# The last expert's rows in a table of their own, with the earlier experts' sums made while it runs

## The chip, the cores and the metric

The kernel runs on one core of one Trainium2 chip. The metric is the time of one execution in microseconds, measured on the device; a profiled execution has a span beside it, from the first to the last instruction of the program.

## The reference, cut to what matters

The reference is a tower of three blocks over 2 x 1024 tokens of 128 features: a token embedding with five experts, a two-layer state-space scan, and a mixture of eight experts. Only the third is touched.

```python
h = tok(x)                                   # embedding, 5 experts
h = h + attn(layernorm(h))                   # two scan layers
h = h + moe(layernorm(h))                    # 8 experts, two per token

def moe(xf):                                 # N = 2048 tokens, d = 128, cap = 640
    topk_p, topk_i = top_k(softmax(xf @ Wr + br), 2)
    ...                                      # pos = place of the token in its expert, keep = pos < cap
    w_norm = w_k / (sum of the token's kept w_k + 1e-9)
    expert_in  = rows of xf, by expert and place
    h          = gelu(expert_in @ W1[e] + b1[e])     # 128 -> 512
    expert_out = h @ W2[e] + b2[e]                   # 512 -> 128
    y[tok] += expert_out[slot] * w_norm              # for both of the token's experts
```

A token's two experts are always different ones, so a token appears at most once in any one expert.

## The kernel before

Tokens lie on the 128 partitions in 16 tiles (`NT`), in four groups of four tiles (`NG`, `TPG`). The program is written by engine, with semaphores between the engines set by hand; within an engine everything runs in the order in which it is written. GpSimd issues all indirect transfers (scatters and gathers), SyncE all others, on a queue of its own.

Early on, SyncE fills two tables in device memory with zeros: `x_rows`, the experts' input rows (L344), and `y_tok`, the experts' output rows, one for each token and each of its two choices (L345). It waits for both fills (`zeroed`, L354) before it loads the first of the scan's inputs over the memory that served as the source of zeros.

After the scan and the router, GpSimd scatters the normalised tokens into `x_rows`, and the eight experts run one after another, on 640 rows each, in five tiles (`ST`):

- SyncE loads the expert's rows and weights two experts ahead (`load_rows`, `load_weights`).
- TensorE transposes the rows, makes the hidden layer in four pieces (`hidden`), and the five output tiles in two parts, of two and three tiles, in a bank each (`outputs`, `PARTS`). ScalarE applies the Gelu between them (L685).
- VectorE works out where each row goes (`destinations`: the token, plus 2048 when the expert is the token's second choice; a row that is empty goes past the end of the table) and adds the bias, part by part (`output`, L1021).
- GpSimd waits for all scatters of the expert before (L498), tells VectorE that an output buffer is free (L499), waits for the part's bias add and issues a scatter for each tile into `y_tok` (L504). A row with no valid place is skipped.

The end of the kernel comes after that. SyncE waits until all rows of all eight experts have landed in `y_tok` (L396), and then loads it, two loads of 256 KB for each group of tokens, one for each choice (L400, into `picked`), in the order of groups 0, 3, 1, 2. VectorE takes groups 0, 1 and 2: for each tile it multiplies the first choice's rows by their weight and adds the running activations `tok`, then does the same with the second choice onto that (L1038, `scalar_tensor_tensor`, four tiles for a group and choice). Group 3 is ScalarE's and GpSimd's: ScalarE scales both choices in place (L692), GpSimd adds them up (L510, L512). SyncE stores each group when it is done (L407).

Of the kernel before, what the change touches and what calls it, by code (L numbers as in the profile page):

```python
# [41 lines left out]
def tower_kernel(nc, ids, emb_gate, tok_w, tok_b, A_log, W_B, b_B, W_C, b_C, W_dt, b_dt,  # L42
# [38 lines left out]

    x_rows = nc.dram_tensor("x_rows", [ROWS, D + 2], F32, kind="Internal").ap()
    y_tok = nc.dram_tensor("y_tok", [TOPK * T, D], F32, kind="Internal").ap()
    c_dram = nc.dram_tensor("c_dram", [NPH, NSPLIT, NS, HALF], F32, kind="Internal").ap()
    b_dram = nc.dram_tensor("b_dram", [NPH, NSPLIT, NS, HALF], F32, kind="Internal").ap()

    ctx = ExitStack()
    with ctx:
# [63 lines left out]
        def bank(i, n=1):  # L152
# [22 lines left out]
        picked = [a_ring[:, 2 * k:2 * k + 2, :].rearrange("p a b -> p (a b)").rearrange("p (j d) -> p j d", d=D)  # L175
                  for k in range(TOPK)]

        lg = sb("lg", [P, NT, NE])
        pr = sb("pr", [P, NT, NE])
        rmax = sb("rmax", [P, 4, NT])  # L180
# [13 lines left out]
        slotk = sb("slotk", [P, TOPK, NT])  # L194
        into = sb("into", [P, TOPK, NT], U32)
        is_second = sb("is_second", [P, ST])
        dest = sb("dest", [P, ST])
        dest_i = [sb(f"dest_i{i}", [P, ST], U32) for i in range(2)]

# [26 lines left out]
        b_in = [sem(f"b_in{i}") for i in range(len(POOLED))]  # L226
        pool_u_ready, dskip_ready, dt_sum = sem("pool_u_ready"), sem("dskip_ready"), sem("dt_sum")
        got = [sem(f"got{g}") for g in range(NG)]
        block = ctx.enter_context(nc.Block())

        def halves(ap):
# [65 lines left out]

        PARTS = ((0, ST // 2), (ST // 2, ST))

        def part_psum(a):  # L300
            return bank(6 + a)[:, 0:(PARTS[a][1] - PARTS[a][0]) * D].rearrange("p (t d) -> p t d", d=D)

# [17 lines left out]
        def _(sp):  # L320
# [22 lines left out]
            sp.wait_ge(emb_in[1], 16 * NT // NSEQ)  # L343
            sp.dma_start(x_rows.rearrange("(p n) d -> p (n d)", p=P), zero).then_inc(zeroed, 16)  # L344
            sp.dma_start(y_tok.rearrange("(p n) d -> p (n d)", p=P), zero[:, 0:TOPK * T * D // P]).then_inc(zeroed, 16)  # L345
            for p in range(NPH):

                sp.wait_ge(bc_ready, 2 * p + 1)
                sp.dma_start(c_dram[p].rearrange("h n l -> (h n) l"), bc[96:P, 0:HALF]).then_inc(c_stored, 16)
                sp.dma_start(b_dram[p].rearrange("h n l -> (h n) l"), bc[0:NSPLIT * NS, 0:HALF]).then_inc(c_stored, 16)  # L350
                sp.wait_ge(c_stored, 32 * (p + 1))
                if p == 0:
                    sp.wait_ge(y_tok_ready, 2 * NG)
                    sp.wait_ge(zeroed, 16 * 2)  # L354
# [33 lines left out]
            with sp.Fori(0, NE // 2 - 1) as k:  # L388
                for i in range(2):
# [3 lines left out]
                    load_rows(e + i + 2, i)  # L393
                    sp.wait_ge(out_psum, 2 * e + 2 * (i + 1))
                    load_weights(e + i + 2, i)
            sp.wait_ge(rows_out, 16 * ST * NE)  # L396
            for g in (0, NG - 1, *range(1, NG - 1)):
                js = slice(TPG * g, TPG * (g + 1))
                for k in range(TOPK):
                    sp.dma_start(picked[k][:, js, :], y_v[:, k, js, :]).then_inc(got[g], 16)  # L400
            for g in range(NG):
                if g < NG - 1:
                    sp.wait_ge(out_ready, TPG * (g + 1))
# [7 lines left out]
        def _(pool):  # L411
# [74 lines left out]
            pool.wait_ge(zeroed, 16 * 2)  # L486
# [9 lines left out]
            for e in range(NE):  # L496
# [4 lines left out]
                for t in range(ST):  # L501
                    if t in (PARTS[0][0], PARTS[1][0]):
# [2 lines left out]
                                         ob[e % 2][:, t, :], None, bounds_check=TOPK * T - 1, oob_is_err=False)\  # L505
                        .then_inc(rows_out, 16)

            js = slice(TPG * (NG - 1), NT)
            pool.wait_ge(weighted, 1)
            own.link(v.tensor_tensor(out_sb[:, js, :], tok[:, js, :], picked[0][:, js, :], ALU.add))  # L510
            pool.wait_ge(weighted, 2)
            v.tensor_tensor(out_sb[:, js, :], out_sb[:, js, :], picked[1][:, js, :], ALU.add).then_inc(out_last, 1)  # L512

        @block.scalar
        def _(act):
# [173 lines left out]
            act.wait_ge(got[NG - 1], 16 * TOPK)  # L689
            for k in range(TOPK):  # L690
                for j in range(TPG * (NG - 1), NT):
                    last = v.activation(picked[k][:, j, :], picked[k][:, j, :], ACT.Copy, scale=wk[:, k, j:j + 1])  # L692
                last.then_inc(weighted, 1)

        @block.vector
        def _(dve):
# [328 lines left out]
            with dve.Fori(0, NE // 2 - 1) as k:  # L1025
                for i in range(2):
                    e = 2 * k
                    rows_next(e + i + 1, 1 - i)
                    output(e + i, i)
            rows_next(NE - 1, 1)  # L1030
            for i in range(2):
                output(NE - 2 + i, i)

            for g in range(NG - 1):
                dve.wait_ge(got[g], 16 * TOPK)
                for k in range(TOPK):
                    for j in range(TPG * g, TPG * (g + 1)):
                        ins = v.scalar_tensor_tensor(out_sb[:, j, :], picked[k][:, j, :], wk[:, k, j:j + 1],  # L1038
                                                     (tok if k == 0 else out_sb)[:, j, :], ALU.mult, ALU.add)
                        if k == 0:  # L1040
                            own.mark(ins)
                        else:
                            ins.then_inc(out_ready, 1)
                    own.need(own.count)

        @block.tensor
        def _(pe):
# [236 lines left out]
            def outputs(e, i):  # L1284
                pe.wait_ge(hid_ready, FC * e + FC + HID_RING)
                for a, (t0, t1) in enumerate(PARTS):
# [4 lines left out]
                                      f == 0, f == FC - 1)  # L1291
                    last.then_inc(out_psum, 1)

            def expert(e, i):
# [16 lines left out]
            outputs(NE - 1, 1)  # L1311


# [36 lines left out]
```

## Time and profile before

| | us |
|---|---|
| median of three runs | 478.1 |
| lowest and highest of the three | 477.69, 480.4 |
| the profiled execution: its time | 477.55 |
| the profiled execution: its span | 475.8 |
| TensorE busy | 317.5 (67%) |
| VectorE busy | 326.6 (69%) |
| GpSimd busy | 313.1 (66%) |
| ScalarE busy | 181.0 (38%) |

The busy shares are averages over stages with different limits: VectorE, GpSimd and TensorE share the scan, which takes from about 70 to 310 us, and the experts run from about 366 us on. The page's 40 slices show the end: over the last two slices, 24 us, TensorE does nothing, and the other engines little. What a change in that stretch is worth is read there, from the chain of waits and the timeline.

### The profile page before, as it was taken

The numbers are of one execution on the slowest core, as the hardware profiler recorded it, in microseconds if no ns is written. First come the engines' busy times: TensorE is split into PE (matmuls) and PEld (weight loads), VectorE is DVE, ScalarE is ACT, GpSimd is POOL, SyncE is SP. The second block draws the span as 40 slices with busy tenths as digits, with TensorE's granted clock in tenths as the row PEclk, the third lists the DMA queues.
The fourth block names the chain that finished last, engine by engine and source line by source line (L and its number), as shares of the span: only waits on it lengthen the run. The fifth ranks groups of instructions, "written<-read, shape, count | busy, mean of one in ns | idle before, by whom it ended". The sixth has DMA issues, their size and how long they took to land.

```text
span 475.8 us, 4129 instructions
## 1 busy us (share of the span) xinstructions
PE 317.5 (67%) x1136; PEld 173.0 (36%) x1136; DVE 326.6 (69%) x601; ACT 181.0 (38%) x238; POOL 313.1 (66%) x210
## 2 busy tenths in 40 slices
PE   0299543887887678876798765975400899999900
PEld 0155221332333233332333323423300688878700
DVE  6678759899996899969999699489660122131115
ACT  1124584258076380764717630143110322333202
POOL 6769506899899687996979964326775045554432
PEclk9999975999899799997889969787555799999975
DMA  3403659908961089510895100021111133433035
GB/s 94 106 11 140 263 184 319 371 24 241 378 216 54 10 265 350 214 55 11 265 371 198 50 0 0 0 90 34 56 39 52 32 118 97 137 104 97 17 104 166
DMA packets 42616, 63.45 MB, mean 133 GB/s; under 512 B 7858, under 2 KB 17643, under 8 KB 42342
## 3 DMA queue, kind: packets, MB, share of 16 engines
q1 hardware_dynamic: 39782, 58.68, 37.5%
q0 software_dynamic: 2816, 4.57, 3.3%
q8 instruction: 7, 0.11, 0.1%
q14 instruction: 11, 0.09, 0.1%
HBM read 53.39 MB, written 11.08 MB: 136 GB/s over the span
## 4 chain that ended last, share of the span: by engine, by line
DVE 38%; PE 29%; issue 14%; DMA 7%; ACT 5%; POOL 4%; SPq 1%; DVEq 0%; POOLq 0%; ACTq 0%
PE ps L1051 27%; DVE h_ring L983 19%; DVE ps L970 5%; DMA big<-in_W 3%; POOL x_rows L492 2%; DVE tok L789 1%; DMA a_ring<-y_tok 1%; DVE ps L839 1%; DVE h_ring L1038 1%; ACT ps L664 1%; POOL g_ring L466 1%; POOL big L421 1%; DVE dt L940 1%; DVE stats L772 1%; DMA big<-in_emb_gate,idx 1%
## 5 line engine op out<-in xcount | busy, mean ns | idle before, releaser
L466 POOL TENSOR_TENSOR g_ring<-h_ring,big 128x1024 f32<-128x1024 f32 x64 | 150.9, 2373 | 61.6 <-issue 33.9
L1051 PE MATMUL ps<-g_ring,ident 128*128 128x512 f32 x256 | 134.0, 654 | 0.9 <-POOL g_ring L466 0.9
L983 DVE TENSOR_TENSOR_SCAN h_ring<-a_ring,ps 128x1024 f32<-128x1024 f32 x48 | 108.3, 2275 | 8.0 <-issue 7.6
L1051 PE MATMUL ps<-split,sel 96*128 96x512 bf16 (+1 forms) x128 | 43.3, 404 | 59.9 <-DVE h_ring L983 57.3
L1051 PE MATMUL ps<-big 128*128 128x128 f32 (+1 forms) x448 | 75.6, 327 | 3.4 <-ACT big L685 1.0
L504 POOL DMA_INDIRECT y_tok<-big,dest_i x40 | 38.8, 971 | 53.3 <-DVE big L1021 42.7
L1051 PEld LDWEIGHTS ps<-g_ring,ident 128*128 128x128 f32 x256 | 53.6, 210 | 55.4 <-issue 45.6
L1051 PEld LDWEIGHTS ps<-big 128*128 128x128 f32 x448 | 59.9, 194 | 16.6 <-issue 5.6
L970 DVE TENSOR_TENSOR ps<-du,ps 128x1024 f32<-128x1024 f32 x48 | 57.4, 1215 | 5.0 <-PE ps L1051 4.8
L664 ACT ACTIVATE a_ring<-dt,negA 128x1024 f32<-128x1024 f32 x48 | 53.6, 1138 | 15.0 <-DVE h_ring L983 13.4
L685 ACT ACTIVATE big<-ps,b_sb 128x640 f32<-128x640 f32 x32 | 25.4, 794 | 74.7 <-PE ps L1051 74.7
L664 ACT ACTIVATE ps<-dt,negA 128x1024 f32<-128x1024 f32 x16 | 17.9, 1118 | 86.0 <-DVE h_ring L983 86.0
L1051 PEld LDWEIGHTS ps<-split,sel 96*128 96x128 bf16 x128 | 10.6, 103 | 101.0 <-DVE h_ring L983 83.8
L492 POOL DMA_INDIRECT x_rows<-big,into x32 | 31.3, 977 | 19.0 <-DVE into L927 9.9
L1021 DVE TENSOR_TENSOR big<-ps,b_bc 128x256 f32<-128x256 f32 (+1 forms) x16 | 7.9, 491 | 44.5 <-PE ps L1051 44.5
L472 POOL TENSOR_TENSOR big<-big,du 128x1024 f32<-128x1024 f32 x16 | 37.7, 2354 | 0.0
L983 DVE TENSOR_TENSOR_SCAN h_ring<-ps,big 128x1024 f32<-128x1024 f32 x16 | 36.3, 2271 | 0.0
L1051 PE MATMUL ps<-tokw,big 128*128 128x512 f32 (+1 forms) x64 | 23.2, 471 | 0.0
L421 POOL DMA_INDIRECT big<-in_emb_gate,idx x16 | 15.5, 969 | 6.6 <-issue 4.4
L1270 PE MATMUL ps<-ident,big 128*128 128x128 f32 x40 | 6.3, 292 | 20.3 <-DMA big<-x_rows 20.3
L1003 DVE COPY big<-ps 128x640 f32<-128x640 f32 x7 | 5.8, 825 | 18.8 <-PE ps L1270 18.8
L789 DVE SCALAR_TENSOR_TENSOR tok<-ps,oh,tok 128x128 f32<-128x128 f32 x64 | 17.2, 340 | 1.1 <-ACT tok L558 1.1
(172 smaller groups left out, 353.4 us busy)
## 6 DMA issues: line engine op xcount, KB each, us to landing
big<-c_dram SPq DMA_DIRECT2D x64, 512.0 KB, 8.2
big<-b_dram SPq DMA_DIRECT2D x32, 256.0 KB, 8.8
big<-in_W SPq DMA_DIRECT2D x16, 256.0 KB, 3.3
x_rows<-big SPq DMA_DIRECT2D x1, 2600.0 KB, 9.6
big<-x_rows SPq DMA_DIRECT2D x8, 325.0 KB, 3.1
y_tok<-big SPq DMA_DIRECT2D x1, 2048.0 KB, 14.0
a_ring<-y_tok SPq DMA_DIRECT2D x8, 256.0 KB, 4.7
out<-h_ring SPq DMA_DIRECT2D x4, 256.0 KB, 2.5
```

What stands on the lines that cost most here:

```text
L421: v.indirect_dma_start(emb[:, j, :], None, emb_gate, bass.IndirectOffsetOnAxis(ap=idx[:, j:j + 1], axis=0)).then_inc(emb_in[h], 16)
L466: v.tensor_tensor(g_ring[:, n % GU, :], h_ring[:, n % GU, :], big[:, u % CR, :], ALU.mult)\
L472: v.tensor_tensor(pool_u[k], pool_u[k], du[:, p % 2, :], ALU.mult).then_inc(pool_u_ready, 1)
L492: v.indirect_dma_start(x_rows, bass.IndirectOffsetOnAxis(ap=into[:, k, j:j + 1], axis=0), z2[:, j, :], None, bounds_check=ROWS - 1, oob_is ...
L504: v.indirect_dma_start(y_tok, bass.IndirectOffsetOnAxis(ap=dest_i[e % 2][:, t:t + 1], axis=0), ob[e % 2][:, t, :], None, bounds_check=TOPK ...
L664: v.activation(a_, dt[:, p % 2, :], ACT.Exp, scale=negA[:, p // NSEQ, n:n + 1]).then_inc(a_ready, 1)
L685: v.activation(hid[i][:, f, :].rearrange("p (a b) -> p a b", a=2), bank(2 * (f % 2), 2).rearrange("p (a b) -> p a b", a=2)[:, :, 0:CAP // ...
L789: ins = v.scalar_tensor_tensor(tok[:, j, :], y, oh[:, j, e:e + 1], tok[:, j, :], ALU.mult, ALU.add)
L970: v.tensor_tensor(bank(2 * (n % 2), 2), du[:, p % 2, :], bank(2 * (n % 2), 2), ALU.mult)\
L983: v.tensor_tensor_scan(h_ring[:, n % GU, :], a_, u_, 0.0, ALU.mult, ALU.add).then_inc(scanned, 1)
L1021: v.tensor_tensor(ob[i][:, t0:t1, :], part_psum(a), b2_bc[:, bass.ds(e, 1), :].broadcast_to([P, t1 - t0, D]), ALU.add)\
L1051: return v.matmul(out_ap, lhsT, rhs, start=start, stop=stop)
```

## The change

The last expert (expert 7) no longer writes into `y_tok`. It gets a table of its own, `y_last`, with one row for each token, which is filled with zeros beside the other two. Its bias add and its scatters go tile by tile, each of its five output tiles in a bank, or a reused bank, of its own. SyncE waits for the rows of the first seven experts only, loads `y_tok` in the order of groups 0 to 3, and after that waits for the last expert's rows and loads `y_last` in four loads, in the order 0, 3, 1, 2.

The sums are regrouped. Behind the last expert's bias adds, VectorE adds both choices from `y_tok` onto `tok` for groups 0 and 1; for groups 2 and 3 ScalarE scales the first choice, GpSimd adds it onto `tok` (after its scatters), and VectorE adds the second choice. One weighted sum is left for `y_last`, with the weight that the token gives to expert 7 (zero for a token that didn't choose it), worked out on VectorE in five small operations: on VectorE for groups 0, 1 and 2, on ScalarE and GpSimd for group 3. The stores come last, as before.

```diff
+    y_last = nc.dram_tensor("y_last", [T, D], F32, kind="Internal").ap()
...
+        LAST_BANKS = (6, 7, 4, 5, 6)
...
             sp.dma_start(y_tok.rearrange("(p n) d -> p (n d)", p=P), zero[:, 0:TOPK * T * D // P]).then_inc(zeroed, 16)
+            sp.dma_start(y_last.rearrange("(p n) d -> p (n d)", p=P), zero[:, 0:T * D // P]).then_inc(zeroed, 16)
...
-                    sp.wait_ge(zeroed, 16 * 2)
+                    sp.wait_ge(zeroed, 16 * 3)
...
-            sp.wait_ge(rows_out, 16 * ST * NE)
-            for g in (0, NG - 1, *range(1, NG - 1)):
+            sp.wait_ge(rows_out, 16 * ST * (NE - 1))
+            for g in range(NG):
                 js = slice(TPG * g, TPG * (g + 1))
                 for k in range(TOPK):
                     sp.dma_start(picked[k][:, js, :], y_v[:, k, js, :]).then_inc(got[g], 16)
+            last_v = y_last.rearrange("(j p) d -> p j d", p=P)
+            sp.wait_ge(rows_last, 16 * ST)
+            for g in (0, NG - 1, *range(1, NG - 1)):
+                js = slice(TPG * g, TPG * (g + 1))
+                sp.dma_start(picked_last[:, js, :], last_v[:, js, :]).then_inc(got_last[g], 16)
...
+            e = NE - 1
+            pool.wait_ge(rows_out, 16 * ST * e)
+            pool.sem_inc(outputs_free, 1)
+            pool.wait_ge(dest_ready, NE)
+            for t in range(ST):
+                pool.wait_ge(last_copied, t + 1)
+                v.indirect_dma_start(y_last, bass.IndirectOffsetOnAxis(ap=dest_i[e % 2][:, t:t + 1], axis=0),
+                                     ob[e % 2][:, t, :], None, bounds_check=T - 1, oob_is_err=False)\
+                    .then_inc(rows_last, 16)
+            for i, g in enumerate(range(NG // 2, NG)):
+                js = slice(TPG * g, TPG * (g + 1))
+                pool.wait_ge(weighted, i + 1)
+                v.tensor_tensor(out_sb[:, js, :], tok[:, js, :], picked[0][:, js, :], ALU.add).then_inc(first_summed, 1)
             js = slice(TPG * (NG - 1), NT)
-            pool.wait_ge(weighted, 1)
-            own.link(v.tensor_tensor(out_sb[:, js, :], tok[:, js, :], picked[0][:, js, :], ALU.add))
-            pool.wait_ge(weighted, 2)
-            v.tensor_tensor(out_sb[:, js, :], out_sb[:, js, :], picked[1][:, js, :], ALU.add).then_inc(out_last, 1)
+            pool.wait_ge(last_weighted, 1)
+            pool.wait_ge(out_ready, TPG)
+            v.tensor_tensor(out_sb[:, js, :], out_sb[:, js, :], picked_last[:, js, :], ALU.add).then_inc(out_last, 1)
...
+            for g in range(NG // 2, NG):
+                act.wait_ge(got[g], 16 * TOPK)
+                for j in range(TPG * g, TPG * (g + 1)):
+                    last = v.activation(picked[0][:, j, :], picked[0][:, j, :], ACT.Copy, scale=wk[:, 0, j:j + 1])
                 last.then_inc(weighted, 1)
+            act.wait_ge(got_last[NG - 1], 16)
+            act.wait_ge(w_last_ready, 1)
+            for j in range(TPG * (NG - 1), NT):
+                last = v.activation(picked_last[:, j, :], picked_last[:, j, :], ACT.Copy, scale=w_last[:, j:j + 1])
+            last.then_inc(last_weighted, 1)
...
+                for t, b in enumerate(LAST_BANKS):
+                    dve.wait_ge(last_psum, t + 1)
+                    v.tensor_tensor(ob[i][:, t, :], bank(b)[:, 0:D], b2_bc[:, e, :], ALU.add).then_inc(last_copied, 1)
...
-            for i in range(2):
-                output(NE - 2 + i, i)
+            output(NE - 2, 0)
+            last_weights()
+            last_output(NE - 1, 1)
...
+            for g in range(NG):
+                dve.wait_ge(got[g], 16 * TOPK)
+                if g < NG // 2:
+                    weigh(g, picked[0], wk[:, 0, :], tok, False)
+                else:
+                    dve.wait_ge(first_summed, g - NG // 2 + 1)
+                weigh(g, picked[1], wk[:, 1, :], out_sb, g == NG - 1)
+            dve.wait_ge(w_last_ready, 1)
             for g in range(NG - 1):
+                dve.wait_ge(got_last[g], 16)
+                weigh(g, picked_last, w_last, out_sb, True)
...
+                for t, b in enumerate(LAST_BANKS):
+                    if t < 2:
+                        pe.wait_ge(out_copied, 2 * e + t + 1)
+                    if t == ST - 1:
+                        pe.wait_ge(last_copied, 1)
+                    for f in range(FC):
+                        last = mm(bank(b)[:, 0:D], hid[i][:, f, t * P:(t + 1) * P], w2b[i][:, f, :], f == 0, f == FC - 1)
+                    last.then_inc(last_psum, 1)
```

`sp`, `pool`, `act`, `dve` and `pe` are SyncE, GpSimd, ScalarE, VectorE and TensorE. `weigh` is the loop of L1037 and L1038 for one group and one choice: four `scalar_tensor_tensor` instructions, one for each tile.

## Rows read from the trace of the kernel before

**Rows 1.** Chain of waits, 440 to 476: start us, us, what.
```profile
447.51 2.07 PE ps L1051 x16
...
449.60 0.43 DVE big L1021
...
450.86 0.97 POOL y_tok L504
...
452.13 0.77 POOL y_tok L504
...
456.17 2.14 DMA y_tok<-big,dest_i
...
458.32 0.38 SPq L400
...
460.95 5.67 DMA a_ring<-y_tok
```

**Rows 2.** Timeline of the end: start us, us, what [idle before it, and who ended that].
```profile
447.51 4.73 PE L1051 MATMUL ps<-big 128*128 128x128 f32 x40 [0.98 <-ACT big L685]
449.60 0.42 DVE L1021 TENSOR_TENSOR big<-ps,b_bc 128x256 f32<-128x256 f32 x1 [5.21 <-PE ps L1051]
...
462.15 1.14 DVE L1038 SCALAR_TENSOR_TENSOR h_ring<-a_ring,wk,tok 128x128 f32<-128x128 f32 x4 [9.31 <-DMA a_ring<-y_tok]
463.32 1.14 DVE L1038 SCALAR_TENSOR_TENSOR h_ring<-a_ring,wk,h_ring 128x128 f32<-128x128 f32 x4
464.30 2.44 ACT L692 ACTIVATE a_ring<-a_ring,wk 128x128 f32<-128x128 f32 x8 [16.84 <-DMA a_ring<-y_tok]
...
465.66 1.27 POOL L510 TENSOR_TENSOR h_ring<-tok,a_ring 128x512 f32<-128x512 f32 x1 [8.53 <-ACT a_ring L692]
466.71 2.24 DVE L1038 SCALAR_TENSOR_TENSOR h_ring<-a_ring,wk,tok 128x128 f32<-128x128 f32 x4 [2.25 <-DMA a_ring<-y_tok]
467.02 1.26 POOL L512 TENSOR_TENSOR h_ring<-h_ring,a_ring 128x512 f32<-128x512 f32 x1
...
471.21 1.14 DVE L1038 SCALAR_TENSOR_TENSOR h_ring<-a_ring,wk,h_ring 128x128 f32<-128x128 f32 x4
```

**Rows 3.** The page's first line.
```profile
span 475.8 us, 4129 instructions
```

**Rows 4.** Stretches: us, busy of PE, PEld, DVE, ACT, POOL; PEclk, DMA share, GB/s.
```profile
450.00:458.30 8.30, 2.25 (x21) 2.05 (x19) 0.58 (x2) 0.00 (x0) 4.86 (x5) 0.92 0.04 8
...
462.00:465.00 3.00, 0.00 (x0) 0.00 (x0) 2.28 (x8) 0.70 (x3) 0.00 (x0) 0.50 1.01 275
```

**Rows 5.** Line L499 from 440 us on: ns min/median/max, first and last start us.
```profile
L499 POOLq EVENT_SEMAPHORE  x1: 17/17/17, 449.2 to 449.2; - x1
```

**Rows 6.** Transfers issued at 458.3 and 462.2 (first, last load): KB, us to landing.
```profile
a_ring<-y_tok SPq DMA_DIRECT2D x1, 256.0 KB, 2.9
...
a_ring<-y_tok SPq DMA_DIRECT2D x1, 256.0 KB, 6.1
```

**Rows 7.** Timeline of GpSimd's scatters, expert 4, a met wait between the two.
```profile
423.54 0.97 POOL L504 DMA_INDIRECT y_tok<-big,dest_i  x1 [0.30 <-issue]
424.91 0.97 POOL L504 DMA_INDIRECT y_tok<-big,dest_i  x1 [0.39 <-issue]
```

**Rows 8.** The page's DMA issues, the two fills: KB, us from issue to landing.
```profile
x_rows<-big SPq DMA_DIRECT2D x1, 2600.0 KB, 9.6
...
y_tok<-big SPq DMA_DIRECT2D x1, 2048.0 KB, 14.0
```

**Rows 9.** Timeline near the fills, and GpSimd's first product of the scan.
```profile
43.41 0.43 SPq L345 DMA_DIRECT2D y_tok<-big  x1
...
63.01 0.91 SPq L361 DMA_DIRECT2D big<-c_dram  x2
...
75.11 2.34 POOL L466 TENSOR_TENSOR g_ring<-h_ring,big 128x1024 f32<-128x1024 f32 x1 [20.18 <-issue]
```

**Rows 10.** Instructions on x_rows: GpSimd's scatters beside the router, ns min/median/max.
```profile
L492 POOL DMA_INDIRECT x_rows<-big,into x32: 970/971/1117, 323.8 to 364.0; - x32
```

More of the change, by code:

```diff
@@ L176, in tower_kernel @@
                   for k in range(TOPK)]
+        picked_last = g_ring[:, 0:2, :].rearrange("p a b -> p (a b)").rearrange("p (j d) -> p j d", d=D)
         lg = sb("lg", [P, NT, NE])
@@ L196, in tower_kernel @@
         is_second = sb("is_second", [P, ST])
+        in_last = sb("in_last", [P, TOPK, NT])
+        w_last = sb("w_last", [P, NT])
         dest = sb("dest", [P, ST])
@@ L228, in tower_kernel @@
         got = [sem(f"got{g}") for g in range(NG)]
+        got_last = [sem(f"got_last{g}") for g in range(NG)]
+        rows_last, last_psum, last_copied = sem("rows_last"), sem("last_psum"), sem("last_copied")
+        first_summed, last_weighted, w_last_ready = sem("first_summed"), sem("last_weighted"), sem("w_last_ready")
         block = ctx.enter_context(nc.Block())
@@ L400, in _ @@
                     sp.dma_start(picked[k][:, js, :], y_v[:, k, js, :]).then_inc(got[g], 16)
+            last_v = y_last.rearrange("(j p) d -> p j d", p=P)
[3 more added lines that the diff above has]
+                sp.dma_start(picked_last[:, js, :], last_v[:, js, :]).then_inc(got_last[g], 16)
             for g in range(NG):
                 if g < NG - 1:
-                    sp.wait_ge(out_ready, TPG * (g + 1))
+                    sp.wait_ge(out_ready, TPG * (g + 2))
                 else:
@@ L485, in _ @@
             pool.wait_ge(origin_ready, 1)
-            pool.wait_ge(zeroed, 16 * 2)
+            pool.wait_ge(zeroed, 16 * 3)
             pool.sem_inc(outputs_free, 2)
@@ L494, in _ @@
                             .then_inc(scattered, 16)
-            for e in range(NE):
+            for e in range(NE - 1):
                 if e > 0:
@@ L687, in _ @@
                                      ACT.Gelu, bias=b1_sb[:, 2 * k + i, f:f + 1]).then_inc(hid_ready, 1)
[L689 to L692, printed above, removed]
+            for g in range(NG // 2, NG):
+                act.wait_ge(got[g], 16 * TOPK)
+                for j in range(TPG * g, TPG * (g + 1)):
+                    last = v.activation(picked[0][:, j, :], picked[0][:, j, :], ACT.Copy, scale=wk[:, 0, j:j + 1])
                 last.then_inc(weighted, 1)
+            act.wait_ge(got_last[NG - 1], 16)
[3 more added lines that the diff above has]
+            last.then_inc(last_weighted, 1)
         @block.vector
@@ L1029, in _, with last_weights @@
                     output(e + i, i)
-            rows_next(NE - 1, 1)
-            for i in range(2):
-                output(NE - 2 + i, i)
-            for g in range(NG - 1):
[L1035 to L1044, printed above, removed]
+            def last_weights():
+                for k in range(TOPK):
+                    own.mark(v.tensor_scalar(in_last[:, k, :], i8f[:, :, k], float(NE - 1), None, ALU.is_equal))
+                own.need(own.count)
+                for k in range(TOPK):
+                    own.mark(v.tensor_tensor(in_last[:, k, :], in_last[:, k, :], wk[:, k, :], ALU.mult))
+                own.need(own.count)
+                v.tensor_tensor(w_last[:, :], in_last[:, 0, :], in_last[:, 1, :], ALU.add).then_inc(w_last_ready, 1)
@@ new lines, in last_output @@
+            def last_output(e, i):
+                dve.wait_ge(rows_in[i], 8 * (e - i) + 16)
+                dve.wait_ge(outputs_free, e + 1)
+                v.tensor_scalar(dest[:, :], xb[i][:, :, D], float(FAR), None, ALU.add).then_inc(dest_sum, 1)
+                dve.wait_ge(dest_sum, e + 1)
+                v.tensor_copy(dest_i[i][:, :], dest[:, :]).then_inc(dest_ready, 1)
+                for t, b in enumerate(LAST_BANKS):
+                    dve.wait_ge(last_psum, t + 1)
+                    v.tensor_tensor(ob[i][:, t, :], bank(b)[:, 0:D], b2_bc[:, e, :], ALU.add).then_inc(last_copied, 1)
@@ new lines, in _, with weigh @@
+            rows_next(NE - 1, 1)
+            output(NE - 2, 0)
+            last_weights()
+            last_output(NE - 1, 1)
+            def weigh(g, rows, w, onto, counts):
+                for j in range(TPG * g, TPG * (g + 1)):
+                    ins = v.scalar_tensor_tensor(out_sb[:, j, :], rows[:, j, :], w[:, j:j + 1], onto[:, j, :],
+                                                 ALU.mult, ALU.add)
+                    if counts:
+                        ins.then_inc(out_ready, 1)
+                    else:
+                        own.mark(ins)
+                own.need(own.count)
@@ new lines, in _ @@
+            for g in range(NG):
+                dve.wait_ge(got[g], 16 * TOPK)
+                if g < NG // 2:
+                    weigh(g, picked[0], wk[:, 0, :], tok, False)
+                else:
+                    dve.wait_ge(first_summed, g - NG // 2 + 1)
+                weigh(g, picked[1], wk[:, 1, :], out_sb, g == NG - 1)
+            dve.wait_ge(w_last_ready, 1)
+            for g in range(NG - 1):
+                dve.wait_ge(got_last[g], 16)
+                weigh(g, picked_last, w_last, out_sb, True)
@@ L1292, in outputs, with last_outputs @@
                     last.then_inc(out_psum, 1)
+            def last_outputs(e, i):
+                pe.wait_ge(hid_ready, FC * e + FC + HID_RING)
+                for t, b in enumerate(LAST_BANKS):
[6 more added lines that the diff above has]
+                    last.then_inc(last_psum, 1)
             def expert(e, i):
@@ L1310, in _ @@
                 hidden(NE - 1, 1, f)
-            outputs(NE - 1, 1)
+            last_outputs(NE - 1, 1)
 def kernel(x, L0_tok_emb_table, L0_tok_gate_table, L0_tok_expert_w, L0_tok_expert_b, L0_attn_A_log, L0_attn_W_B,
```

## The prediction

> **What bounds the kernel now.** I read three views in turn: the page for where the span goes, the chain of waits from 440 us on for what ends last, and the timeline of the same stretch for what stands idle beside that chain. The change touches only the end of the kernel and one transfer near its start, so the stages between don't enter the sum.
>
> The chain [rows 1] tells the end in one line. TensorE makes the last expert's first two output tiles (447.51 to 449.58), VectorE adds the bias, GpSimd issues five scatters from 450.86 on, the last of them is landed at 458.31 (456.17 + 2.14), and only then SyncE issues the eight loads of the token table (458.32). The loads land until 468.3, VectorE's last weighting ends at 472.35 (471.21 + 1.14 in [rows 2]), and the span ends 3.45 us later, at 475.8 [rows 3], with the last stores. So 458.32 to 472.35, 14.0 us, is a phase that does nothing but load 2 MB and weigh it. The stretches say what is idle meanwhile [rows 4]: from 450.0 to 458.3 the DMA engines are 4% busy and VectorE works 0.58 of 8.3 us, and from 462 to 465 the DMA engines are full. The load phase is bound by the DMA engines, and ahead of it they have nothing to do. That is the room that the change goes for.
>
> **The change, part by part.** Each sum is made against the profiled execution: span 475.8, time 477.55, which is 0.55 under the median of the three runs (478.1).
>
> *When the loads can start.* They now wait for seven experts, not eight. GpSimd itself waits for the same count in the kernel before, and its next instruction, L499, runs at 449.2 [rows 5]. So the eight loads start at 449.2 where they started at 458.32: 9.1 us earlier. The first of them landed 2.9 us after its issue, the last 10.0 us after the first issue (issued 462.2, 6.1 to landing) [rows 6], one each 1.0 us between. Taken over: group 2's pair, the sixth load, lands as before at first issue + 8.3 (460.95 + 5.67 against 458.32 in [rows 1]), so at 457.5, and group 3's pair at 449.2 + 10.0 = 459.2.
>
> *The last expert's scatters.* GpSimd starts the first one 0.83 us after the add that it waits for (449.60 + 0.43 to 450.86). Now the first tile alone is enough: half of 2.07 us of TensorE and a 128x128 add are over by 448.9, before 449.2, so the count of the seven experts decides and the first scatter starts at about 450.05, 0.8 us earlier. But there is a wait ahead of each tile now. Scatters follow each other at 1.27 us without a wait (450.86, 452.13 in [rows 1]), at 1.37 with one that is already met [rows 7]. Four times 1.37 puts the last at 455.5 and its landing at 457.7. The tile-by-tile scatter is therefore worth 0.6 us: GpSimd's issue is the limit, not the tiles.
>
> *The last table.* Four loads of 256 KB go out at 457.7, behind what is left of the eight. With the first four loads' spacing from before (the fourth had landed when ScalarE began at 464.30, 6.0 after the first issue), groups 0, 3, 1, 2 land at 460.6, 461.5, 462.7, 463.7.
>
> *The weighting that runs beside it.* VectorE: a group of four tiles costs 1.17 us (462.15 to 463.32 in [rows 2]). Groups 0 and 1 take two each and are over by 457.7. Groups 2 and 3 go through ScalarE and GpSimd first: ScalarE needs 1.36 us from its first scaling until GpSimd starts (464.30 to 465.66), GpSimd 1.27 for the sum. Group 2: 457.5 + 1.36 + 1.27 = 460.2, with GpSimd done with its scatters at 456.5. Group 3: 459.2 + 1.36 + 1.27 = 461.85.
>
> Here lies the price that the change doesn't show on its face. In the kernel before, four weightings took 2.24 us instead of 1.14 while GpSimd's sum L512 ran beside them [rows 2]: VectorE lost 1.1 us. GpSimd's sum of group 3 (460.6 to 461.85) falls on VectorE's work on group 2 (from 460.2), which so ends at 462.5, not 461.4. Group 3 follows, to 463.65. GpSimd's last sum starts then and falls on VectorE's final three groups: 3 x 1.17 + 1.1 = 4.6, end 468.25. The last table has landed 3 us before VectorE asks for it, so its loading is covered, by that much.
>
> *The end.* 468.25 + the 3.45 from VectorE's end to the span's end = 471.7, against 475.8: **4.1 us less**. 477.55 - 4.1 = 473.45, and 0.55 more as a median: 474.0.
>
> *What costs nothing, and under what cover.* The fill of the new table with zeros is 1 MB more on SyncE's queue near 43.8 us. The two fills before it landed 9.6 and 14.0 us after their issues [rows 8], the second at 57.4 (43.41 + 14.0); 4648 KB in those 14.0 us is 3.1 us for 1024 KB, so 60.5. SyncE next needs the count for the load at 63.0, and GpSimd the loaded data at 75.1 [rows 9]: 2.5 us of cover, and what ran over it would be paid by the main loop 1 to 1 only beyond the slack up to 75.1. VectorE's five small operations for the last weights and the shorter destination stand in its 5.21 us of idle time ahead of 449.60 [rows 2]. The five bias adds of one tile each follow TensorE's tiles (4.73 us for five) and end by 452.6. TensorE's new waits are for banks that VectorE had read out before that idle time began, at 444.4.
>
> *What the trace doesn't show.* No row has a scatter's landing beside 2 MB of loads. From below: 2.14 us as it is. From above: 3.2 us more, the difference between the first and the last load's landing in the backlog (6.1 - 2.9) [rows 6]. I take nearly nothing, since one scatter carries 64 KB; up to 3.0 the cover above pays for it. How much the scatters stretch the loads is open in the same way: 0 to 5 x 1.17 us (2.14 less the 0.97 of issue), and I take 0.
>
> The Trainium skill ("DMA: Bandwidth & Descriptors", Queues, rings and completion order) states that each DMA engine takes turns between its queues packet by packet, so a scatter on GpSimd's queue would not stand behind the whole backlog on SyncE's. No row before the change has the two together.
>
> **The rivals.** *The pre-sums are hidden.* If neither of GpSimd's two sums holds VectorE up (it could start between two weightings, or GpSimd be the one that waits), VectorE does group 2 by 461.4, group 3 by 463.05, the last three by 466.55: span 470.0, time 472.3. Against it: the one such meeting in the trace cost 1.1 us.
>
> *The weightings starve the scatters.* Groups 0 and 1 occupy VectorE from 453.0 to 457.7 while GpSimd issues its scatters three to five. If GpSimd can't issue meanwhile, the last scatter lands up to 4.7 us later, at 462.4; the last table's groups 1 and 2 land at 467.5 and 468.4, group 3's sum again holds VectorE 1.1, and VectorE ends at 470.95: span 474.4, time 476.7, 0.3% under the median. Against it: 32 scatters issued beside the router's arithmetic on VectorE took 970 to 1117 ns [rows 10], so hardly any was held up; but little of that arithmetic had two whole tiles as inputs.
>
> The Trainium skill ("SBUF — State Buffer", Who interferes with whom) has it that a VectorE instruction with two SBUF inputs contends with a GpSimd instruction that reads SBUF, and infers that issuing scatters needs only the other interface. By that the starvation would not come, and both pre-sums would cost their 1.1 us, the forecast above.
>
> *The loads are stretched: slower.* The eight loads now share the DMA engines with five scatters. VectorE's final groups can't start before group 3's pair has gone through ScalarE, GpSimd and VectorE, so each microsecond on that pair is a microsecond at the end. At the upper bound, 5 x 1.17 = 5.9 us, it lands at 465.1 and the span ends at 477.6, time 479.9. It decides from 4.1 us on, a landing after 463.3. Against it: 320 KB of scatters is 1.2 us at the 275 GB/s of the full stretch [rows 4], so this needs the engines to stand idle during each scatter.
>
> *That the change doesn't do what it says*: the loads starting no earlier than 458. The counts leave no room for it, since GpSimd's L499 passed the same count at 449.2.
>
> **How the numbers follow.** Forecast 474.0: 0.60 (its own range 472.6 to 475.4). Pre-sums hidden, 472.3: 0.20. Starved scatters or another 2 to 3 us given back, 476.7: 0.14. Loads stretched, 479.9: 0.06. The range reaches down to the second case less 0.8 and up to the third: 471.5 to 476.7. By over 0.5% (2.4 us, about what a measurement of this kernel can tell from no change) faster is under 475.7: the first two cases, 0.80. Within: 0.14. Slower: 0.06.
>
> **What would show it.** In the profile of the changed kernel: the first load of y_tok issued near 449.2 and landings a microsecond apart until 459.2; five scatters of the last expert about 1.37 us apart from 450.05; loads of y_last near 457.7; two groups of four weightings of about 2.2 us instead of 1.14, each beside a sum on GpSimd; VectorE free of waits from about 460.2 to 468.2. VectorE idle for y_last after 464 would say that the scatters' landing is late; a last y_tok landing after 460.5 that loads and scatters get in each other's way; a first product of GpSimd after 75.1 that the third fill is not covered. The forecast is wrong if the end is bound by that landing and not by VectorE.

## The result, and the profile after

The kernel takes 477.36 us (median of 20 runs) where the kernel before takes 479.99 (20 runs): ratio 0.9952, interval 0.9938 to 0.9967. By the ratio, that is 2.3 us less (1.6 to 3.0; the two medians are 2.6 apart), where 4.1 were forecast; 477.36 lies outside the range of 471.5 to 476.7.

The profiled execution of the kernel before (477.55) was one of its quickest, and its front ran 1 us ahead: TensorE began the last expert's output tiles at 447.51 in it, and at 448.56 in the kernel after. So I count the end from there. From those tiles to the end of the span it took 475.8 - 447.51 = 28.3 us before, and 475.3 - 448.56 = 26.7 after: 1.6 less.

The chain of waits of the kernel after, 440 us on (start us, us, what), against [rows 1]:

```profile
448.56 4.75 PE ps L1116 x40
...
456.40 5.00 DMA y_last<-big,dest_i
...
461.41 0.36 SPq L416
...
462.36 4.56 DMA g_ring<-y_last
...
468.69 1.05 DVE h_ring L1091 x4
```

The wait of 5.67 us for `y_tok` is gone from the chain. In its place stand the landing of the last scatter, 5.00 us where it was 2.14, and the load of the last table.

The timeline of the same stretch (start us, us, engine, line, what, [idle before it and who ended that]), against [rows 2]:

```profile
450.25 6.42 SPq L411 DMA_DIRECT2D a_ring<-y_tok  x8
451.16 0.97 POOL L530 DMA_INDIRECT y_last<-big,dest_i  x1 [2.09 <-DVE big L1082]
452.43 0.97 POOL L530 DMA_INDIRECT y_last<-big,dest_i  x1 [0.30 <-issue]
...
456.40 0.97 POOL L530 DMA_INDIRECT y_last<-big,dest_i  x1 [0.30 <-issue]
...
461.25 1.28 ACT L721 ACTIVATE a_ring<-a_ring,wk 128x128 f32<-128x128 f32 x4 [0.49 <-DMA a_ring<-y_tok]
461.41 2.01 SPq L416 DMA_DIRECT2D g_ring<-y_last  x4
462.25 3.32 DVE L1091 SCALAR_TENSOR_TENSOR h_ring<-a_ring,wk,h_ring 128x128 f32<-128x128 f32 x8 [2.24 <-POOL h_ring L537]
462.61 1.38 POOL L537 TENSOR_TENSOR h_ring<-tok,a_ring 128x512 f32<-128x512 f32 x1 [0.49 <-ACT a_ring L721]
465.14 1.28 ACT L726 ACTIVATE g_ring<-g_ring,w_last 128x128 f32<-128x128 f32 x4 [2.62 <-DMA g_ring<-y_last]
465.49 1.13 DVE L1091 SCALAR_TENSOR_TENSOR h_ring<-g_ring,w_last,h_ring 128x128 f32<-128x128 f32 x4
466.50 1.26 POOL L541 TENSOR_TENSOR h_ring<-h_ring,g_ring 128x512 f32<-128x512 f32 x1 [2.51 <-ACT g_ring L726]
466.65 3.93 SPq L423 DMA_DIRECT2D out<-h_ring  x4
467.02 2.73 DVE L1091 SCALAR_TENSOR_TENSOR h_ring<-g_ring,w_last,h_ring 128x128 f32<-128x128 f32 x8 [0.40 <-DMA g_ring<-y_last]
```

The loads go out 1.69 us after the tiles begin, which is what 449.2 meant in the kernel before (1.7), and the idle stretch of [rows 4] is filled (busy us of PE, PEld, DVE, ACT, POOL; PEclk; DMA share; GB/s):

```profile
450.00:458.30 8.30, 3.30 (x30) 3.10 (x28) 4.11 (x16) 0.00 (x0) 5.00 (x5) 0.96 0.89 235
```

So the work did move under the last expert. VectorE's last weighting ends at 469.75, 21.2 us after the tiles begin (24.8 before: 3.6 less). But the span ends 5.5 us after that, where it was 3.45. That is where the gain went. The stores fill only the first part of it, until 472.8; in the last 2.5 us no compute or transfer stands. The rows of the program's closing instructions show what does. Before (ns min/median/max, then when it starts):

```profile
L88 POOLq DRAIN  x1: 8582/8582/8582, 467.0 to 467.0; - x1
...
L88 SPq COMPARE_BRANCH  x1: 37/37/37, 475.4 to 475.4; - x1
```

and after:

```profile
L89 POOLq DRAIN  x1: 8582/8582/8582, 466.5 to 466.5; - x1
...
L89 SPq COMPARE_BRANCH  x1: 38/38/38, 472.8 to 472.8; - x1
```

SyncE's branch comes right behind its wait for the last store. The stores were all landed at 475.4 before and at 472.8 after; counted from the tiles that is 3.65 us sooner (2.6, and the 1.05 by which the tiles began later). GpSimd closes its program with a DRAIN, and that takes 8.58 us in both: it ends at 475.6 before and at 475.1 after, and the last semaphore instructions of all engines follow within 0.2 us. Before, stores and drain were level; after, the drain is last, 2.3 us behind the stores.

### The profile page after: what moved, and what is told of

It reads as the page before. It is cut to its first block, busy times and chain, and to the rows that moved or that the text cites. A ratio compares the mean times of both kernels' runs of the same rounds, so it can differ in the third digit from the quotient of the medians.

```text
span 475.3 us, 4163 instructions
## 1 busy us (share of the span) xinstructions
PE 318.4 (67%) x1136; PEld 173.1 (36%) x1136; DVE 330.7 (70%) x620; ACT 182.6 (38%) x242; POOL 314.7 (66%) x211
## 4 chain that ended last, share of the span: by engine, by line
DVE 37%; PE 31%; issue 13%; DMA 7%; ACT 5%; POOL 3%; SPq 1%; DVEq 0%; POOLq 0%; ACTq 0%
PE ps L1116 30%; DVE h_ring L1017 19%; DVE ps L1004 5%; DMA big<-in_W 3%; POOL x_rows L508 2%; DVE tok L823 1%; DVE ps L873 1%; DMA y_last<-big,dest_i 1%; DMA g_ring<-y_last 1%; ACT ps L693 1%; POOL big L437 1%; DVE dt L974 1%; DVE stats L806 1%; DMA big<-in_emb_gate,idx 1%; DMA big<-x_rows 1%
## 5 line engine op out<-in xcount | busy, mean ns | idle before, releaser
L520 POOL DMA_INDIRECT y_tok<-big,dest_i x35 | 34.0, 972 | 49.4 <-DVE big L1055 40.2
L693 ACT ACTIVATE ps<-dt,negA 128x1024 f32<-128x1024 f32 x16 | 17.9, 1118 | 85.8 <-DVE h_ring L1017 85.8
L1055 DVE TENSOR_TENSOR big<-ps,b_bc 128x256 f32<-128x256 f32 (+1 forms) x14 | 6.9, 491 | 37.3 <-PE ps L1116 37.3
L1037 DVE COPY big<-ps 128x640 f32<-128x640 f32 x7 | 5.8, 824 | 18.6 <-PE ps L1335 18.6
## 6 DMA issues: line engine op xcount, KB each, us to landing
y_last<-big SPq DMA_DIRECT2D x1, 1024.0 KB, 15.9
```

What stands on the lines that cost most here:

```text
L520: v.indirect_dma_start(y_tok, bass.IndirectOffsetOnAxis(ap=dest_i[e % 2][:, t:t + 1], axis=0), ob[e % 2][:, t, :], None, bounds_check=TOPK ...
L693: v.activation(a_, dt[:, p % 2, :], ACT.Exp, scale=negA[:, p // NSEQ, n:n + 1]).then_inc(a_ready, 1)
L1055: v.tensor_tensor(ob[i][:, t0:t1, :], part_psum(a), b2_bc[:, bass.ds(e, 1), :].broadcast_to([P, t1 - t0, D]), ALU.add)\
```

## The experiments

**The theory**: GpSimd's closing drain ends a fixed time after GpSimd's last instruction, so the end can't come sooner than the start of the last sum plus some 8.6 us, and the change moved it by too little. **The rival**: VectorE, the last table's landing and the stores, which follow each other closely now, set the end, and the drain only reaches to it. Two smaller questions stood beside it: whether the third fill costs anything, and what the scatters and the loads do to each other.

**after_again**, the changed kernel once more, as the mark on the same chip as the next three.

> The changed kernel as it is, as the mark for the other three on this chip. Theory (GpSimd's closing drain): the drain on GpSimd takes 8.58 us from the start of GpSimd's last sum, as in the profiles of both kernels, and the span ends some 0.25 us behind it, about 2.5 us after the last store has landed. Rival (VectorE and the stores set the end): the drain's end moves with the last store's landing. Time against the kernel before: 0.995.

Measured: 476.35 us, ratio 0.9941 (0.9922 to 0.9960). The drain takes 8583 ns from 466.8, and SyncE has its stores at 473.1, in a span of 475.6: the drain is last again, by 2.3 us.

**fill_only**, the kernel before with the third fill alone:

```diff
             sp.dma_start(y_tok.rearrange("(p n) d -> p (n d)", p=P), zero[:, 0:TOPK * T * D // P]).then_inc(zeroed, 16)
+            sp.dma_start(y_last.rearrange("(p n) d -> p (n d)", p=P), zero[:, 0:T * D // P]).then_inc(zeroed, 16)
...
-                    sp.wait_ge(zeroed, 16 * 2)
+                    sp.wait_ge(zeroed, 16 * 3)
```

> The kernel before with the third fill of zeros (1 MB) alone; the new table is not used. The prediction said that it costs nothing: ratio 1.000, the first loads of the scan's inputs issued when the stores of their source have landed, near 63 us. Rival (the fill costs at the front, as the changed kernel's profile stands 1.05 us later at 448 us): 1.0 us more, ratio 1.002.

Measured: 479.25 us, ratio 0.9999 (0.9984 to 1.0013). The fill costs nothing that can be told, and the 1 us at the front of the two profiles is not its doing. Its landing took 16.0 us from its issue at 44.04, so it was over near 60.0, and the load that waits for it goes out at 63.4 (start us, us, what):

```profile
61.65 0.42 SPq L352 DMA_DIRECT2D b_dram<-bc  x1
63.39 0.91 SPq L363 DMA_DIRECT2D big<-c_dram  x2
```

**pool_late**, the changed kernel with an idle write at the end of GpSimd's program:

```diff
             v.tensor_tensor(out_sb[:, js, :], out_sb[:, js, :], picked_last[:, js, :], ALU.add).then_inc(out_last, 1)
+            v.memset(z, 0.0)
```

> The changed kernel with one more instruction at the very end of GpSimd's program, a memset of some 1.75 us on memory that nobody reads, behind the sum that group 3's store waits for; it only writes, and nothing waits for it. Theory (closing drain): the drain starts 1.3 us later (with the memset's start) and the span is 1.3 to 1.75 us longer than the changed kernel's, though the stores land as before. Rival (VectorE and the stores): no change, since GpSimd is done before the last store lands.

Measured: 478.10 us against 476.35 for the changed kernel on the same chip, 1.75 more (ratio to the kernel before 0.9977, 0.9959 to 0.9995, against 0.9941). Nothing waits for the memset, and the end moved by about its length. Its rows, timeline and closing instructions:

```profile
465.56 1.26 POOL L541 TENSOR_TENSOR h_ring<-h_ring,g_ring 128x512 f32<-128x512 f32 x1 [2.51 <-ACT g_ring L727]
...
466.75 1.81 POOL L542 MEMSET h_ring<- 128x2048 f32 x1
```

```profile
L89 POOLq DRAIN  x1: 10308/10308/10308, 465.5 to 465.5; - x1
...
L89 SPq COMPARE_BRANCH  x1: 38/38/38, 471.8 to 471.8; - x1
```

The stores were in at 471.8, earlier than in the changed kernel's profile, and the span still ended at 476.1. The drain doesn't begin 1.3 us later, as was expected; it begins with the sum as before, and it is its length that grew, from 8.58 to 10.31: it is issued early and ends 7.3 us after GpSimd's last instruction does (466.75 + 1.81 = 468.56, to 475.8).

**pool_free**, the changed kernel with all sums on VectorE, so that GpSimd ends with its last scatter:

```diff
-            for i, g in enumerate(range(NG // 2, NG)):
...
-            v.tensor_tensor(out_sb[:, js, :], out_sb[:, js, :], picked_last[:, js, :], ALU.add).then_inc(out_last, 1)
...
-                if g < NG // 2:
-                    weigh(g, picked[0], wk[:, 0, :], tok, False)
-                else:
-                    dve.wait_ge(first_summed, g - NG // 2 + 1)
-                weigh(g, picked[1], wk[:, 1, :], out_sb, g == NG - 1)
+                weigh(g, picked[0], wk[:, 0, :], tok, False)
+                weigh(g, picked[1], wk[:, 1, :], out_sb, False)
             dve.wait_ge(w_last_ready, 1)
-            for g in range(NG - 1):
+            for g in range(NG):
```

> The changed kernel with GpSimd's three sums and ScalarE's scalings gone: VectorE does all four groups itself, both choices and the last table, in the order 0 to 3, so GpSimd's last instruction is the last scatter. Theory (closing drain): the drain starts near 457 and is over long before the stores; the span ends some 0.4 us after the last store, VectorE ends 0.4 us earlier than in the changed kernel (no held-up weightings, eight more groups' worth of work in idle time): 2 to 3 us less than the changed kernel, ratio 0.990 against the kernel before. Rival (VectorE and the stores set the end): 0.4 us less than the changed kernel.

Measured: 472.79 us, ratio 0.9872 (0.9853 to 0.9892): 3.6 us less than the changed kernel on the same chip, with more work on VectorE. Its closing rows:

```profile
L89 POOLq DRAIN  x1: 10323/10323/10323, 453.3 to 453.3; - x1
...
L89 SPq COMPARE_BRANCH  x1: 38/38/38, 469.8 to 469.8; - x1
```

The drain is over at 463.6, and the span ends at 470.2, 0.4 us after the stores. This kernel moves two things, though: it takes away the pre-sums as well as the last sum. The next one takes away the last sum alone.

**last_on_dve**, the changed kernel with only group 3's last sum given to VectorE. ScalarE's scaling for it goes too, and SyncE loads `y_last` in the order of groups 0 to 3 and stores each group when VectorE is done with it. (Neither is shown below; pool_free has the same on SyncE.)

```diff
-            js = slice(TPG * (NG - 1), NT)
-            pool.wait_ge(last_weighted, 1)
-            pool.wait_ge(out_ready, TPG)
-            v.tensor_tensor(out_sb[:, js, :], out_sb[:, js, :], picked_last[:, js, :], ALU.add).then_inc(out_last, 1)
...
-            for g in range(NG - 1):
+            for g in range(NG):
                 dve.wait_ge(got_last[g], 16)
                 weigh(g, picked_last, w_last, out_sb, True)
```

> The changed kernel with one thing undone: group 3's last sum is VectorE's as well, so GpSimd ends with the pre-sum of group 3 (and ScalarE with its scalings for it); the pre-sums stay. Theory (GpSimd's closing drain ends 7.3 us after its last instruction and set the changed kernel's end): the drain is over before the last store has landed, and the span ends 0.4 us behind that store; VectorE ends as before the edit (four more weightings, 1.05 us, against 0.55 us that the sum took from it and 0.4 us of waiting), so 2.5 to 3 us less than the changed kernel, ratio 0.989. Rival (VectorE and the stores): 0.7 us less at most.

Measured: 472.01 us, ratio 0.9867 (0.9841 to 0.9892). Timeline and closing rows:

```profile
459.63 3.32 DVE L1079 SCALAR_TENSOR_TENSOR h_ring<-a_ring,wk,h_ring 128x128 f32<-128x128 f32 x8 [2.15 <-POOL h_ring L534]
460.00 1.36 POOL L534 TENSOR_TENSOR h_ring<-tok,a_ring 128x512 f32<-128x512 f32 x1 [0.50 <-ACT a_ring L714]
462.98 4.29 DVE L1079 SCALAR_TENSOR_TENSOR h_ring<-g_ring,w_last,h_ring 128x128 f32<-128x128 f32 x16
```

```profile
L89 POOLq DRAIN  x1: 8685/8685/8685, 460.0 to 460.0; - x1
...
L89 SPq COMPARE_BRANCH  x1: 38/38/38, 469.5 to 469.5; - x1
```

The drain ends at 468.7, under the stores, and the span at 469.9. The interval of this kernel and that of pool_free cover each other: whether the pre-sums on ScalarE and GpSimd help or harm, these runs can't tell, and it is the one sum at the very end that cost. Either kernel is quicker than both the kernel before and the changed one.

The drain is not all of that cost. Counted from the tiles, this span is 22.8 us and the changed kernel's 26.7: of the 3.9 us between them, 2.1 are the drain's lead (475.3 against the 473.2 at which the changed kernel would have ended by its stores), and 1.8 are stores that landed sooner. VectorE ends 1.0 us sooner here (20.2 after the tiles), and in this execution the loads of `y_tok` took 1.1 us less, which is taken up below. The stores are in 2.2 us after VectorE's end instead of 3.0: one store goes out behind that end here (467.3), and two in the changed kernel (469.77 and 470.1), where group 3's store stands behind group 2's.

**before_pool_free**, the same step in the kernel before, with no new table: group 3's sums go to VectorE, ScalarE's scalings go, and SyncE loads in the order of groups 0 to 3 (neither is shown below).

```diff
-            js = slice(TPG * (NG - 1), NT)
-            pool.wait_ge(weighted, 1)
-            own.link(v.tensor_tensor(out_sb[:, js, :], tok[:, js, :], picked[0][:, js, :], ALU.add))
-            pool.wait_ge(weighted, 2)
-            v.tensor_tensor(out_sb[:, js, :], out_sb[:, js, :], picked[1][:, js, :], ALU.add).then_inc(out_last, 1)
...
-            for g in range(NG - 1):
+            for g in range(NG):
                 dve.wait_ge(got[g], 16 * TOPK)
```

> The kernel before, without the new table, with only group 3's sums moved from ScalarE and GpSimd to VectorE. Theory: in the kernel before the drain (over at 475.56) and the last store (landed about 475.3) were level, so both have to move for a gain; here the drain goes away with the scatters, VectorE loses the 1.1 us that GpSimd's sum cost it and does eight more weightings as the loads land, ending about 0.8 us earlier, and the stores are paced by it: 1.5 us less, ratio 0.997. Rival (ScalarE and GpSimd were real help): 2.3 us of weighting more on VectorE, 1.2 us slower, ratio 1.0025.

Measured: 476.54 us, ratio 0.9943 (0.9921 to 0.9964), about what the whole change gives, with almost only deleted lines. The profile, counted from the tiles (448.11 to 474.9), gives the 1.5 us that were expected; the timing gives 2.7 us, and the expected ratio of 0.997 lies just outside its interval. VectorE ends 24.2 us after the tiles (24.8 before) though it does eight more weightings, and the drain is over at 465.0, 9.5 us before the stores:

```profile
L88 POOLq DRAIN  x1: 9983/9983/9983, 455.0 to 455.0; - x1
...
L88 SPq COMPARE_BRANCH  x1: 38/38/38, 474.5 to 474.5; - x1
```

**tile_only**, the kernel before with the tile-by-tile output of the last expert alone, into the same table:

```diff
                 for t in range(ST):
-                    if t in (PARTS[0][0], PARTS[1][0]):
+                    if e == NE - 1:
+                        pool.wait_ge(last_copied, t + 1)
+                    elif t in (PARTS[0][0], PARTS[1][0]):
                         pool.wait_ge(out_copied, OUT_RING + 2 * e + (t > 0) + 1)
```

with `last_output` and `last_outputs` as in the change.

> The kernel before with the last expert's output tile by tile alone (banks, bias adds and scatters), into the same table; loads and sums as before. The prediction gave it 0.6 us: the first scatter 0.8 us earlier, then 1.37 us apart. By the changed kernel's profile the scatters are 1.27 us apart where the wait is met: 1.0 us. Ratio 0.998 to 0.999. Rival: nothing, since the waits between the scatters give it back.

Measured: 477.70 us, ratio 0.9982 (0.9961 to 1.0002), which the timing alone can't tell from nothing. The profile can: counted from the tiles (447.16 here) the loads go out at 9.8 us, against 10.8 before (458.32 - 447.51).

```profile
449.74 0.97 POOL L509 DMA_INDIRECT y_tok<-big,dest_i  x1 [2.08 <-DVE big L1039]
...
454.84 0.97 POOL L509 DMA_INDIRECT y_tok<-big,dest_i  x1 [0.30 <-issue]
456.99 5.30 SPq L403 DMA_DIRECT2D a_ring<-y_tok  x8
```

Five scatters start within 5.10 us, 1.27 or 1.28 apart: the four waits between them, met when GpSimd comes to them, cost nothing.

**loads_late**, the changed kernel with the loads of `y_tok` held back until the last expert's rows have landed:

```diff
             sp.wait_ge(rows_out, 16 * ST * (NE - 1))
+            sp.wait_ge(rows_last, 16 * ST)
```

> The changed kernel, with the loads of the first table held back until the last expert's rows have landed too, so that scatters and loads don't meet. Theory (the scatters' landing waits behind the loads in the DMA engines): the last scatter lands 2.1 us after it starts, not 5.0, and the eight loads take 10 us again from the first issue to the last landing, not 11. Rival (the new table's scatters land slowly in themselves): 5.0 us again. The time: some 6 to 8 us more than the changed kernel, as the loads are no longer beside the last expert.

Measured: 485.55 us in its one run, 8 us more than the changed kernel's median. The landing of the five scatters, here and then in the changed kernel (issues from 450 us on; median us to landing last):

```profile
y_last<-big,dest_i POOLq DMA_INDIRECT x5, 2.1
```

```profile
y_last<-big,dest_i POOLq DMA_INDIRECT x5, 4.9
```

So the loads do slow the scatters' landing, from 2.1 to 4.9 us. The reverse didn't come out as expected. The train of eight loads, from its first issue until ScalarE gets group 3, takes 11.0 us here, with no scatter in flight (459.40 to 470.40), as it does in the changed kernel (450.25 to 461.25); and 9.9 us in last_on_dve, with the scatters beside it (448.76 to 458.64).

```profile
459.40 6.45 SPq L412 DMA_DIRECT2D a_ring<-y_tok  x8
...
470.40 1.28 ACT L722 ACTIVATE a_ring<-a_ring,wk 128x128 f32<-128x128 f32 x4 [0.51 <-DMA a_ring<-y_tok]
```

With the scatters beside it the train took 10.9 us in after_again and 10.4 in pool_late, so it varies by 1 us from one execution to another. loads_late doesn't free the scatters of blame by itself, as four loads of the last table follow the train there from 465.90 on, while its last part is still landing; but 9.9 us with the scatters is no longer than the 10.0 of the kernel before. No run shows the scatters stretching the train, and what makes it vary stays open.

**All profiles, by the two candidates for the end** (us; the drain's end is its start plus its length, the difference is to the end of GpSimd's last instruction):

| kernel | GpSimd's last instruction ends | drain ends | difference | SyncE has its stores | span |
|---|---|---|---|---|---|
| before | 468.28, sum | 475.6 | 7.3 | 475.4 | 475.8 |
| after | 467.76, sum | 475.1 | 7.3 | 472.8 | 475.3 |
| after_again | 468.11, sum | 475.4 | 7.3 | 473.1 | 475.6 |
| fill_only | 469.56, sum | 476.9 | 7.3 | 476.6 | 477.1 |
| pool_late | 468.56, memset | 475.8 | 7.3 | 471.8 | 476.1 |
| loads_late | 476.11, sum | 483.4 | 7.3 | 481.9 | 483.6 |
| tile_only | 467.15, sum | 474.5 | 7.3 | 474.2 | 474.7 |
| pool_free | 456.37, scatter | 463.6 | 7.3 | 469.8 | 470.2 |
| last_on_dve | 461.36, sum | 468.7 | 7.3 | 469.5 | 469.9 |
| before_pool_free | 457.73, scatter | 465.0 | 7.3 | 474.5 | 474.9 |

The span ends 0.2 or 0.3 us after the drain or 0.4 us after SyncE's branch, whichever is later, in all ten.

## Why the prediction was wrong, step by step

**The step that failed** is the last term of the sum: "468.25 + the 3.45 from VectorE's end to the span's end". I took the 3.45 us for the stores behind VectorE's last weighting. They were two things that happened to end within 0.2 us of each other: the stores, and GpSimd's closing drain, 7.3 us behind a sum that had ended 4 us before VectorE did. The change brought VectorE's end forward by 3.6 us and the end of GpSimd's last instruction by 1.6 us (20.8 us after the tiles begin, then 19.2), and the span followed GpSimd: 1.6 us. The row was there to be read: the 8.58 us of DRAIN stood among the closing instructions, and 467.0 + 8.58 is the end of the span. I had read the chain of waits only, which ends with VectorE's last weighting, and added what was left of the span as one fixed tail.

Had the drain not been last, the changed kernel's span would have ended 0.4 us after its stores, at 473.2, 24.6 us after the tiles and 3.7 less than before: the forecast of 4.1, less 0.4. last_on_dve comes near that kernel, and it goes further than the forecast, since its VectorE is neither held up a second time nor waits, its loads happened to take 1.1 us less, and only one store is left behind VectorE's end.

**What moved GpSimd's last sum.** With the drain read and all other figures of the prediction kept, the sum from 463.65 would have ended at 464.92, the drain at 472.2 and the span at 472.4: 3.4 us less than before, not 4.1. It was 1.6, as the sum began 17.9 us after the tiles and not 16.1. VectorE was done with group 3 at 465.57 (17.0), but the sum still waited for ScalarE, and ScalarE had waited 2.62 us for group 3's rows of `y_last`. So the late landing of the last scatter did reach the end of the span, over ScalarE, GpSimd and the drain: by 0.9 us, as an estimate from these rows (466.50 - 465.57). The prediction counted 3 us of cover for that landing, up to VectorE's first weighting of `y_last`. On the way through ScalarE its own figures leave 0.8 (461.5 + 1.36 against 463.65).

**The median.** The 0.55 us on top of the profiled time came from three runs. Over 20 runs the kernel before has its median 2.44 us above 477.55. That makes 1.9 of the 3.4 us between the forecast 474.0 and the measured 477.36; the rest is the gain that was too small.

**The other steps.**

- *When the loads can start*: right, 1.69 us after the tiles, as forecast.
- *The scatters' issue*: first start right to 0.1 us (forecast 2.54 after the tiles, measured 2.60). The price of the waits was wrong: 1.27 apart, not 1.37, so the tile-by-tile part is worth 1.0 us in the profile of tile_only, not 0.6.
- *The scatters' landing*: forecast 2.14, bounded by 3.2 more, measured 5.00. I took the lower end, and it was near the upper one. For VectorE the 3 us of cover nearly sufficed: the last table's first group had landed when VectorE came to it, and only the second made it wait, 0.40 us. For group 3's rows they did not, as said above.
- *The loads' length*: forecast 10.0 us from the first issue, measured 11.0. This moved groups 2 and 3 by 1 us, and VectorE's end by 0.45 (21.2 us after the tiles against 20.7), as the second hold-up below cost less than forecast. Why it took longer stays open.
- *The sums of GpSimd that hold up VectorE*: right for the first, eight weightings in 3.32 us, 1.1 more than they take alone. The second cost 0.55 us instead of 1.1: VectorE was waiting for the last table during part of it. In after_again, where that sum and VectorE's last eight weightings begin together, they take 3.27 us and not 2.73.
- *The fill*: right. Forecast to land at 60.5, it landed near 60.1 in the kernel after (44.24 + 15.9), and fill_only is at 0.9999.
- *The rivals*: the starved scatters didn't come; one scatter of the five took 1.11 us instead of 0.97 beside VectorE's weightings. The loads took 1.0 us more, far from the 4.1 at which they were to decide. (The 477.6 of that rival is some 0.6 too high: by the prediction's own figures group 3's pre-sum is ready at 461.85 and VectorE only at 462.5, so the first 0.65 us of a late pair cost nothing.) The pre-sums were not hidden, and the loads started when they should. The mechanism that decided was none of the four.

The Trainium skill ("DMA: Bandwidth & Descriptors", Queues, rings and completion order) lets a scatter take turns with the loads packet by packet. The five scatters landed 4.9 us after their issue in the median, 2.8 later than alone, so the turns were not free; but the first of them didn't wait for the 11 us of loads ahead of it either. The Trainium skill's rule on two SBUF inputs ("SBUF — State Buffer", Who interferes with whom) agrees with the trace at 1.1 us for the first sum.

## What to carry to other kernels

The end of a program can be set by another engine than the one that the chain of waits ends with: list each engine's last instruction and what closes its program, and carry every one of them through the change. An engine with a long closing drain should finish first, so give its last bit of work to another engine, even a busier one; here that alone was worth about as much as the new table (0.9943 against 0.9952, with intervals that overlap, and far less code), and the two together give 0.9867. A tail that is taken over from the profile before as "from A's end to the span's end" holds only if A sets it, which a look at the second latest chain tells.

## What the runs showed of the hardware that was not expected

GpSimd's closing DRAIN ends 7.3 us after GpSimd's last instruction in all ten profiles of the table above, whether that is a sum, a memset or a scatter. The Trainium skill ("VectorE: DVE Perf Modes", The DRAIN you can't avoid) tells of DRAINs that the runtime puts before and behind a kernel, about 12 ns each on all five engines. The rows here stand at the program's own line (L88 or L89), one for each engine, and in the kernel after only SyncE's is of that size, 13 ns: ScalarE's took 1.30 us, VectorE's 1.49, TensorE's 2.20 and GpSimd's 8.58. Whether they are of the same kind no run here shows. What the 7.3 us consist of, and whether a program that issues no scatters has them too, was not tried.
